# Constants in the identity's load, row 0 of the queries ahead, table loads behind the inverse sums' copy, feed-forward in two waits

## Chip, cores and metric

One Trainium2 chip (trn2), all 8 cores, one launch, no communication between the cores. The time is the device time of the slowest core in microseconds. Batch entry b runs on cores 2b and 2b+1; both compute the whole of its first three layers, and each computes its own 128 of the 256 token rows of the last one.

## What is computed

Four transformer layers in a row on x (4 x 256 x 128, float32), with a shared context ctx (4 x 256 x 128). Cut to what matters:

```
# L0: 16 heads of 8, causal self-attention, then cross-attention on the context
energy  = Q @ K.T                                   # per head
lengths = sum(energy[:, :, 0, :] != 0, axis=-1)      # nonzero energies of query row 0
energy  = where(cols >= lengths, -inf, energy)       # (and above the diagonal, in self-attention)
z       = softmax(energy / sqrt(8)) @ V * mask
x1 = LN(x + z); x2 = LN(x1 + cross(x1, ctx)); x = LN(x2 + fc2(relu(fc1(x2))))

# L1: 16 heads, temperature sqrt(128), additive biases (16 x 256 x 256) in both attentions
out = LN(x + self(x)); out = LN(out + cross(x, ctx))
x   = LN(out + relu(relu(out @ W1 + b1) @ W2 + b2))  # W1: 128 x 512, W2: 512 x 128

# L2: 8 heads of 16, cross-attention, then a recurrence over the 256 tokens, 64 states
x = x + cross(LN(x), LN(ctx));  U = (LN(x) @ W_in.T + b_in) @ Bmat
s_t = silu(s_(t-1) @ A.T) + u_t;  x = x + states @ Cmat + mod

# L3: 16 heads of 8, masked self- and cross-attention
x = LN(x + self(x)); x = LN(x + cross(x, ctx)); x = LN(x + gelu(x @ W1 + b1) @ W2 + b2)
```

## The kernel before, in words

Each core holds 256 tokens as two tiles of 128; a tile is a lane (0, 1). The kernel has three parts: phase 1 (L0, L1, L2 up to the recurrence's input), the recurrence as 14 rounds over three stretches of tokens, and phase 3 (L3, one tile).

**Planner.** `Plan` writes the order of phase 1 and phase 3 by hand-tuned strings and an internal clock (`Clock`). Its items are *scores*, *turn* and *values* of a group of four heads, and *steps*: single products and vector work of a lane (`Step`). Every engine walks through the same list and takes its own part. A step waits for its lane's count `after`: the step before it, `k - 1`, but `k - 2` for `ff1 1`, which has the same input as `ff1 0`. `OTHERS` names steps of the other lane that must be done too. Strings `FILLERS1` and `FILLERS3` give the number of fillers that TensorE runs ahead of each item: matmuls of 384 bf16 columns on zeros whose result nobody reads (`keep_warm`, L785).

**A group of heads.** TensorE writes scores into two banks (L838; masks and length masks by matmul ahead, L819 and L832), VectorE takes minus the maximum (L1224; with bias L1219), ScalarE takes exp with the row sums (L1119), TensorE turns the probabilities (L856), ScalarE and VectorE copy them (L1132, L1234), TensorE multiplies them with the values into `mixed` (L876). After a job's last group: `invert` (VectorE, reciprocal of the sums), `spread` (TensorE turns it, L900; ScalarE copies it to `inverse_rows`, L1153), `normalize` (VectorE, `mixed` times `inverse_rows` to ZT, L1421), then the projection.

**Start.** SyncE issues all loads in a row (L714): x, ident, blocks (128 x 10), the first three L0 weights, diagonal and iota, context, the other L0 weights, cols (128 x 10), qk_biases (128 x 6), masks and so on. VectorE first waits for blocks and makes three small `q_scales` of them (L1519). The order is turn X (both lanes), project k (both), project q of lane 0, `lengths l0s`, then the scores. `place_queries` scales the q product into four blocks (L1293), and for tile 0 of L0S and L0C writes then, from that result, `q_row0`: 16 columns a row block, query row 0 of each head (L1296). TensorE multiplies `q_row0` with the keys (L895, a product of 256 columns). VectorE first casts ident and diagonal to bf16 (L1389, L1390), marks the nonzeros (L1392), sums them (L1393) and writes `length_mask` (L1394).

**Feed-forward of L1 and L3.** `ff1 0` and `ff1 1` are two products each (L895), each followed on ScalarE by two activations into `hidden` (L1162), ReLU in L1, GELU in L3. `ff2` waits for all four chunks of `hidden`, multiplies them in one accumulation (L895, eight matmul records), and VectorE adds bias or residual (L1447 in L1, L1312 in L3) and goes on to the layer norm. Of a layer norm, GpSimd computes the reciprocal root (L771, L775).

**Tables.** ScalarE has one set of functions loaded at a time. It uses exp first; behind its copy in the last turn of a phase it runs a one-column activation of the set that comes next, SiLU in phase 1 and GELU in phase 3, which brings the load with it (L1179), and one of exp in phase 3 (L1184).

## Time and profile before

| | |
|---|---|
| median of 3 runs | 255.67 us (254.54 to 255.77) |
| profiled execution | 255.08 us; span of its slowest core (7) 251.8 us |
| spans of the 8 cores | 250.1 to 251.8 us |
| busy, share of the span | TensorE 90%, its weight loads 59%, VectorE 58%, ScalarE 58%, GpSimd 8% |
| chain that ended last | TensorE 52%, VectorE 17%, ScalarE 17%, issue 7%, GpSimd 3%, DMA 2% |
| loads | 14.8 MB, in the first fifth of the span |

Times are microseconds from the span's start. A row of the order of time gives start, duration, engine (PE TensorE, PEld its weight load, DVE VectorE, ACT ScalarE, POOL GpSimd, SPq SyncE's issue), line, operation, tile written and tiles read, and in brackets how long the engine stood idle before it and what ended that. L numbers are lines of the kernel before. TensorE's busy share counts fillers.

### The profile page before, as it was taken

The page shows a single profiled execution, that of the slowest core. Times are in us where ns is not written, and L with a number is a line of the kernel's source. Part 1 is how long each engine was busy: PE and PEld are TensorE (multiplying, and loading weights), DVE is VectorE, ACT ScalarE, POOL GpSimd, SP SyncE. Part 2 cuts the span into 40 slices and gives each one's busy share as a digit, 9 for nine tenths or more (in the row PEclk, how much of TensorE's full clock was granted, in tenths as well). Part 3 has the DMA queues.
Part 4 walks back from the last instruction along what each step waited for, and adds up shares of the span by engine and source line. Part 5 has one row for each costly group of instructions (what it writes and reads, how often), then busy time and mean ns, then how long its engine had stood idle before and what let it go on. Part 6 is the DMA issues. An engine that isn't in the chain of part 4 may idle for free.

```text
span 251.8 us, 5785 instructions; the slowest of 8 cores (250.1 to 251.8 us)
## 1 busy us (share of the span) xinstructions
PE 226.1 (90%) x2109; PEld 147.9 (59%) x2109; DVE 146.7 (58%) x525; ACT 145.5 (58%) x524; POOL 20.3 (8%) x60
## 2 busy tenths in 40 slices
PE   8789999989999889889999999899989989988892
PEld 4456666556656456566666666565569656646551
DVE  2355568667686767657756957645530576456532
ACT  2156576157787395578776832276449658329630
POOL 7000011100021101000000213110200000000011
PEclk9999999999999999999999999999999999999997
DMA  4999999910000000000000000000000000000000
GB/s 82 310 301 253 327 346 341 336 70 3 0 4 3 1 0 3 0 3 1 4 0 3 0 3 3 0 4 0 3 0 3 0 0 3 1 0 4 3 0 20
DMA packets 3777, 15.32 MB, mean 61 GB/s; under 512 B 800, under 2 KB 2464, under 8 KB 2848
## 3 DMA queue, kind: packets, MB, share of 16 engines
q1 hardware_dynamic: 3744, 14.89, 19.2%
q8 instruction: 19, 0.31, 0.6%
q14 instruction: 14, 0.11, 0.2%
HBM read 14.82 MB, written 0.07 MB: 59 GB/s over the span
## 4 chain that ended last, share of the span: by engine, by line
PE 52%; DVE 17%; ACT 17%; issue 7%; POOL 3%; DMA 2%; SPq 0%; POOLq 0%; ACTq 0%; DVEq 0%
ACT probs L1119 11%; PE scores L838 11%; PE turned L856 10%; PE mixed L876 7%; PE chain_ps L895 6%; PE scores L895 4%; DVE minus_max L1224 3%; PE turned L785 3%; DVE probs L1219 3%; ACT probs_t L1132 3%; DMA w_l<-in_w_l 2%; POOL rstd L775 2%; PE scores L1011 2%; PE turned L1013 2%; PE scores L824 1%
## 5 line engine op out<-in xcount | busy, mean ns | idle before, releaser
L1119 ACT ACTIVATE probs<-probs,minus_max 128x256 f32<-128x256 f32 x96 | 47.5, 496 | 24.3 <-DVE minus_max L1219 24.3
L856 PE MATMUL turned<-ident,probs 128*128 128x128 f32 x336 | 47.4, 279 | 5.4 <-ACT probs L1119 4.9
L1119 ACT ACTIVATE probs<-scores,minus_max 128x256 f32<-128x256 f32 (+1 forms) x80 | 35.1, 458 | 28.4 <-DVE minus_max L1224 28.4
L785 PE MATMUL turned<-filler 128*128 128x384 bf16 x220 | 47.1, 339 | 1.2 <-POOL filler L748 1.2
L856 PEld LDWEIGHTS turned<-ident,probs 128*128 128x128 f32 x336 | 36.3, 141 | 15.9 <-issue 11.0
L1132 ACT ACTIVATE probs_t<-turned 128x512 f32<-128x512 f32 (+1 forms) x57 | 31.1, 573 | 9.0 <-PE turned L856 8.9
L1224 DVE TENSOR_REDUCE minus_max<-scores 128x2 f32<-128x512 f32 (+1 forms) x40 | 23.3, 631 | 15.6 <-PE scores L838 15.5
L1234 DVE COPY probs_t<-turned 128x512 f32<-128x512 f32 (+1 forms) x31 | 20.8, 672 | 16.9 <-PE turned L856 16.8
L785 PEld LDWEIGHTS turned<-filler 128*128 128x128 bf16 x220 | 21.6, 103 | 14.9 <-issue 5.4
L1219 DVE CUSTOM_DVE_ANT_0 probs<-scores,bias 128x256 f32<-128x256 f32 x64 | 23.2, 421 | 11.3 <-PE scores L838 11.2
L771 POOL TENSOR_TENSOR variance<-moments,eps 128x1 f32<-128x1 f32 x21 | 4.1, 194 | 226.2 <-DVE moments L1249 226.2
L838 PE MATMUL scores<-x_keys,queries 32*128 32x256 f32 (+1 forms) x160 | 19.2, 372 | 0.0
L1119 ACT ACTIVATION_READ_ACCUMULATOR probs<-probs,minus_max 128x1 f32 x96 | 17.9, 187 | 0.0
L1119 ACT ACTIVATION_READ_ACCUMULATOR probs<-scores,minus_max 128x1 f32 x80 | 16.8, 211 | 0.0
L876 PE MATMUL mixed<-probs_t,x_values 128*32 128x128 f32 x288 | 13.6, 280 | 2.0 <-ACT probs_t L1132 1.0
L838 PEld LDWEIGHTS scores<-x_keys,queries 32*128 32x128 f32 x160 | 12.4, 185 | 4.6 <-issue 3.7
L1219 DVE CUSTOM_DVE_ANT_0 probs<-scores,added 128x256 f32<-128x256 f32 x32 | 11.5, 420 | 4.3 <-PE scores L838 4.3
L785 PE MATMUL mixed<-filler 128*128 128x384 bf16 x65 | 13.6, 327 | 0.0
L876 PEld LDWEIGHTS mixed<-probs_t,x_values 128*32 128x32 f32 x288 | 7.3, 108 | 8.6 <-ACT probs_t L1132 4.6
L775 POOL TENSOR_TENSOR rstd<-variance,minus_half 128x1 f32<-128x1 f32 x21 | 11.5, 549 | 1.6
L876 PE MATMUL mixed<-probs_t,values_l0c 128*32 128x128 f32 x192 | 9.0, 279 | 2.3 <-ACT probs_t L1132 1.8
L1013 PE MATMUL turned<-filler 128*64 128x224 bf16 x42 | 10.2, 259 | 0.0
(226 smaller groups left out, 315.2 us busy)
## 6 DMA issues: line engine op xcount, KB each, us to landing
bias<-in_bias SPq DMA_DIRECT2D x4, 2048.0 KB, 30.9
w_l<-in_w_l SPq DMA_DIRECT2D x2, 1024.0 KB, 14.5
rows<-in_rows SPq DMA_DIRECT2D x1, 1728.0 KB, 14.2
rows<-in_rows SPq DMA_DIRECT2D x1, 448.0 KB, 6.0
w_l<-in_w_l SPq DMA_DIRECT2D x1, 384.0 KB, 13.9
w_l<-in_w_l SPq DMA_DIRECT2D x1, 320.0 KB, 5.7
w_l<-in_w_l SPq DMA_DIRECT2D x1, 192.0 KB, 5.9
w<-in_w SPq DMA_DIRECT2D x1, 192.0 KB, 16.9
```

Of the source, the lines that this page charges most:

```text
L775: pool.tensor_tensor(rstd[st.lane][:, :], variance[st.lane][:, :], minus_half[:, :], ALU.pow)\
L785: pe.matmul(warm_bank[bank], filler[:, 0:P], filler[:, :], start=bank != MIXED_BANK, stop=True, skip_group_check=True)
L838: last = pe.matmul(scores[:, bank + u, v * S:v * S + seen], queries[a, s][rows_of, j, :], keys[a][rows_of, 0:seen], start=(v == 0 and not ...
L856: last = pe.transpose(turned[:, half, q * S + c * P:q * S + (c + 1) * P], probs[gi % 2][:, 2 * half + q, c * P:(c + 1) * P], ident[:, :])
L876: last = pe.matmul(mixed[SPREAD * pos:SPREAD * (pos + 1), 0:P], tile_values(a, c)[:, at:at + SPREAD], probs_t[gi % 2][:, pos * S + c * P:p ...
L895: return pe.matmul(out[:, at:at + width], lhs, rhs, start=start, stop=stop)
L1013: pe.matmul(turned[0:NS, 0, 0:SCAN_FILLER], filler[:, 0:NS], filler[:, 0:SCAN_FILLER], start=True, stop=True)
L1119: last = act.activation(probs[gi % 2][:, pos, 0:seen], src, ACT.Exp, bias=minus_max_of(a, s, m, slice(pos, pos + 1)), scale=-1.0 if a.adde ...
L1132: act.activation(kept_part(probs_t[gi % 2][:, part * 512:(part + 1) * 512], a, s), kept_part(turned[:, part, :], a, s), ACT.Copy).then_inc ...
L1219: last = dve.tensor_tensor_reduce(probs[par][:, pos, :], src[:, pos, :], added_l3[a] if a.bias is None else pair_bias[a.bias, s][:, m, pos ...
L1224: last = dve.tensor_reduce(minus_max_of(a, s, m, half), src[:, half, :], axis=AX.X, op=ALU.max, negate=True)
L1234: dve.tensor_copy(kept_part(probs_t[gi % 2][:, 512:1024], a, s), kept_part(turned[:, 1, :], a, s))\
```

## The change

Five edits:

1. ident's load carries 26 more columns: the three scales (4 + 4 + 2, multiplied on the host) and `row0_scales` (16). blocks, its load, its semaphore and the three VectorE products go. The q/k biases become 6 more columns of cols, and their load goes.
2. For tile 0 of L0S and L0C, `q_row0` is written first, straight from the product's bank, with a semaphore of its own, `row0_ready`, for which the lengths' product waits instead of the query step. The scaled queries follow.
3. The two casts come ahead of VectorE's wait for the lengths' product.
4. The one-column activation that brings the table moves from behind the last turn's copy to behind the last `spread` step's copy, in both phases.
5. `ff2` waits for the step before its last one (`after` = k - 2), multiplies two chunks, then waits for k - 1 and multiplies the other two.

Fillers, in the planner's strings: ahead of turn X of lane 0, 5 becomes 4; ahead of project k of lane 0, 4 becomes 5; ahead of `lengths l0s`, 6 becomes 2; ahead of the first scores, 9 becomes 10; in L1 ahead of `ff2` of lane 0, 5 becomes 1, and ahead of turn X2 of lane 1, 10 becomes 11; in L3 ahead of the last attention projection, 3 becomes 1, and ahead of `ff2`, 5 becomes 1.

```diff
-        self.after = self.k - (2 if name.startswith("ff1 1") else 1)
+        self.after = self.k - (2 if self.what == "ff2" or name.startswith("ff1 1") else 1)
...
         for other in OTHERS.get((name, lane), []):
-            if other[1] != lane:
+            if other[1] != lane and not (name == "lengths l0s" and self.done[other].of_q):
...
-        cols = sb("cols", [P, len(COLS)])
+        cols = sb("cols", [P, len(COLS) + len(BIASED)])
+        qk_biases = cols[:, len(COLS):]
...
-        ident = sb("ident", [P, P])
+        ident_in = sb("ident_in", [P, P + 4 + 4 + 2 + 16])
+        ident = ident_in[:, 0:P]
+        row0_scales = ident_in[:, P + 10:P + 26]
...
-            load("ident", ident[:, :], t["ident"])
-            load("blocks", blocks_in[:, :], t["blocks"])
+            load("ident", ident_in[:, :], t["ident"])
...
-            load("cols", qk_biases[:, :], t["qk_biases"])
...
                 elif w == "lengths":
+                    pe.wait_ge(row0_ready, 1 + a.lengths)
                     last = product(0, S, q_row0[:, :], keys[a][:, :])
...
                     for f in range(FC):
+                        if f == FC // 2:
+                            steps_done({st.lane: st.k - 1})
                         last = product(0, P, hidden[:, s, f, :], weight(a.layer, "ff2")[:, f * P:(f + 1) * P],
...
-                    if (plan.jobs[n], m) == last_group:
-                        act.activation(unused[:, :], ones[:, 0:1], ACT.Silu if ph == 1 else ACT.Gelu)
                 elif kind == "step":
                     lane_step(n)
+                    if n.what == "spread" and n.job == len(plan.jobs) - 1:
+                        act.activation(unused[:, :], ones[:, 0:1], ACT.Silu if ph == 1 else ACT.Gelu)
...
+                if a.lengths is not None and st.tile == 0:
+                    dve.tensor_tensor(q_row0[:, :].rearrange("p (i k) -> p i k", i=4)[:, :, 0:4],
+                                      step_bank(st)[:, 0:1].unsqueeze(1).to_broadcast([P, 4, 4]),
+                                      row0_scales.rearrange("p (i j) -> p i j", i=4), ALU.mult)\
+                        .then_inc(row0_ready, 1)
...
-                if a.lengths is not None and st.tile == 0:
-                    link(last)
-                    last = dve.tensor_tensor(q_row0[:, :].rearrange("p (i k) -> p i k", i=4)[:, :, 0:4],
-                                             out[:, :, 0:1].rearrange("p j o -> p o j").to_broadcast([P, 4, 4]),
-                                             row_blocks.unsqueeze(2).to_broadcast([P, 4, 4]), ALU.mult)
...
+                if st.name == "lengths l0s":
+                    need("consts")
+                    dve.tensor_copy(ident16[:, :], ident).then_inc(consts_cast, 1)
+                    dve.tensor_copy(diagonal[:, :], diagonal_in[:, :]).then_inc(consts_cast, 1)
                 if st.on_pe:
                     dve.wait_ge(sig[f"product_ready{st.lane}"], st.product)
...
-            need("blocks")
-            for (blocks, scale), scales in q_scales.items():
-                last = dve.tensor_scalar(scales[:, :], block_rows[blocks], scale, None, ALU.mult)
-            link(last)
+            need("ident")
```

## Rows read from the trace of the kernel before

**Rows 1.** The list of cores: span, and mean granted TensorE clock.
```profile
core 0: 250.1 us, clock 0.995
core 1: 251.2 us, clock 0.995
...
core 7: 251.8 us, clock 0.994
```

**Rows 2.** Core 7 in order of time: start us, us, engine, line, operation, [idle].
```profile
8.13 0.46 PE L895 MATMUL scores<-XT,w_l 128*128 128x128 f32 x2 [1.03 <-DMA w_l<-in_w_l]
...
11.10 1.63 PE L785 MATMUL turned<-filler 128*128 128x384 bf16 x9
...
11.58 0.41 DVE L1392 TENSOR_SCALAR nonzero<-chain_ps 128x256 bf16<-128x256 f32 x1
...
12.49 0.35 DVE L1394 TENSOR_SCALAR length_mask<-added,lengths 128x256 bf16<-128x256 f32 x1
...
12.94 0.38 PE L819 MATMUL scores<-diagonal,ident 128*128 128x256 bf16 x2 [0.21 <-issue]
```

**Rows 3.** Order of time: core 0's first scores; core 1's fillers, first scores.
```profile
11.24 0.38 PE L819 MATMUL scores<-diagonal,ident 128*128 128x256 bf16 x2 [0.21 <-issue]
...
5.00 1.68 PE L785 MATMUL turned<-filler 128*128 128x384 bf16 x5 [0.62 <-DMA ident<-in_ident]
...
12.27 0.38 PE L819 MATMUL scores<-diagonal,ident 128*128 128x256 bf16 x2 [0.21 <-issue]
```

**Rows 4.** Core 7's chain of waits, start: start us, us, what.
```profile
1.64 0.42 SPq L714
...
2.10 5.89 DMA w_l<-in_w_l
...
9.55 0.70 DVE queries L1293
...
10.27 0.19 DVE q_row L1296
...
10.60 0.67 PE chain_ps L895 x2
```

**Rows 5.** Core 7 in order of time, L1's feed-forward, lane 0.
```profile
150.50 0.63 ACT L1162 ACTIVATE hidden<-chain_ps,cols 128x128 f32<-128x128 f32 x2
...
151.18 1.16 PE L895 MATMUL scores<-w_l,hidden 128*128 128x128 f32 x8
...
151.82 0.37 DVE L1253 SCALAR_TENSOR_TENSOR centred<-Z,moments,rows 128x128 f32<-128x128 f32 x1
...
152.38 0.29 DVE L1447 TENSOR_TENSOR Z<-scores,rows 128x128 f32<-128x128 f32 x1 [0.18 <-PE scores L895]
```

**Rows 6.** Core 7 in order of time, end of phase 1.
```profile
179.62 0.38 DVE L1253 SCALAR_TENSOR_TENSOR centred<-X,moments,rows 128x128 f32<-128x128 f32 x1
...
180.02 0.29 DVE L1421 TENSOR_TENSOR ZT<-mixed,inverse_rows 128x128 f32<-128x128 f32 x1
```

**Rows 7.** Core 7 in order of time, end of phase 3.
```profile
237.73 0.60 ACT L1132 ACTIVATE probs_t<-turned 128x512 f32<-128x512 f32 x1 [1.32 <-PE turned L856]
...
238.34 1.28 ACT L1179 ACT_TABLE_LOAD   x1
...
240.04 0.29 DVE L1421 TENSOR_TENSOR ZT<-mixed,inverse_rows 128x128 f32<-128x128 f32 x1 [1.18 <-ACT inverse_rows L1153]
```

**Rows 8.** Core 7 in order of time, the feed-forward of phase 3.
```profile
243.78 0.71 PE L895 MATMUL chain_ps<-ZT,w_l 128*128 128x128 f32 x4
...
245.73 1.16 PE L895 MATMUL scores<-w_l,hidden 128*128 128x128 f32 x8
```

**Rows 9.** Core 7, a stretch: busy by engine, granted clock, DMA share, GB/s.
```profile
3.00:3.50 0.50, 0.50 (x3) 0.22 (x2) 0.00 (x0) 0.00 (x0) 0.50 (x1) 1.00 1.63 27
```

**Rows 10.** Core 7 in order of time, same steps behind L1S.
```profile
145.99 0.60 ACT L1132 ACTIVATE probs_t<-turned 128x512 f32<-128x512 f32 x1 [1.32 <-PE turned L856]
...
147.92 0.29 DVE L1421 TENSOR_TENSOR ZT<-mixed,inverse_rows 128x128 f32<-128x128 f32 x1 [0.54 <-PE mixed L876]
```

More of the change, by code:

```diff
@@ L589, in build @@
         context_attentions = (L0C, L1C, L2A, L3C)
-        q_scales = {(a.blocks, a.scale): sb(f"q_scales{i}", [P, a.blocks]) for i, a in enumerate((L0S, L1S, L2A))}
-        qk_biases = sb("qk_biases", [P, len(BIASED)])
+        q_scales = {(a.blocks, a.scale): ident_in[:, P + 4 * i:P + 4 * i + a.blocks] for i, a in enumerate((L0S, L1S, L2A))}
         x_keys = sb("x_keys", [P, S])
@@ L642, in build @@
         chain_ps = pb("chain_ps", [P, 512])
-        loaded = {k: sem(f"loaded_{k}") for k in ("x", "ident", "l0", "l0_rest", "cols", "blocks", "consts", "context", "rows0", "masks", "masks3",
+        loaded = {k: sem(f"loaded_{k}") for k in ("x", "ident", "l0", "l0_rest", "cols", "consts", "context", "rows0", "masks", "masks3",
                                                   "rows", "l1", "l2", "l3", "bias10", "bias11", "bias00", "bias01")}
@@ L660, in build @@
         root_ready = sem("root_ready")
+        row0_ready = sem("row0_ready")
         step_z, step_h, step_state = sem("step_z"), sem("step_h"), sem("step_state")
@@ L977, in tensor_phase @@
                         .then_inc(count_ready, 1)
-        LOADS = {"x": 16, "ident": 16, "l0": 16, "l0_rest": 16, "cols": 2 * 16, "blocks": 16, "consts": 2 * 16, "context": 16, "rows0": 16,
+        LOADS = {"x": 16, "ident": 16, "l0": 16, "l0_rest": 16, "cols": 16, "consts": 2 * 16, "context": 16, "rows0": 16,
                  "masks": 16, "masks3": 4 * 16, "rows": 16, "l1": 16, "l2": 2 * 16, "l3": 16, "bias10": 16, "bias11": 16,
@@ L1101, in scalar_phase @@
         def scalar_phase(act, ph, plan, sig, need):
-            last_group = plan.jobs[-1], plan.jobs[-1][0].groups - 1
             def core_exp(n, m):
@@ L1384, in vector_phase @@
                 elif w == "lengths":
-                    need("ident")
-                    need("consts")
-                    if a is L0S:
-                        dve.tensor_copy(ident16[:, :], ident[:, :]).then_inc(consts_cast, 1)
-                        dve.tensor_copy(diagonal[:, :], diagonal_in[:, :]).then_inc(consts_cast, 1)
                     link(dve.tensor_scalar(nonzero[:, :], bank[:, 0:S], 0.0, None, ALU.not_equal))
@@ L1588, in _host_arrays @@
     p, k = np.arange(P), np.arange(S)
-    shared["ident"] = np.eye(P, dtype=np.float32)
     shared["iota"] = np.tile(k.astype(np.float32), (P, 1))
-    shared["blocks"] = np.concatenate([(p // ROW_TILE)[:, None] == np.arange(4)] + [
-        (p % ROW_TILE // (ROW_TILE // n))[:, None] == np.arange(n) for n in (4, 2)], 1).astype(np.float32)
-    shared["qk_biases"] = np.stack([by_bias[n].reshape(P) for n in BIASED], 1)
+    rows_of_block = ((p // ROW_TILE)[:, None] == np.arange(4)).astype(np.float32)
+    scaled = [((p % ROW_TILE // (ROW_TILE // a.blocks))[:, None] == np.arange(a.blocks)) * np.float32(a.scale)
+              for a in (L0S, L1S, L2A)]
+    shared["ident"] = np.concatenate([np.eye(P)] + scaled + [
+        (rows_of_block[:, :, None] * scaled[0][:, None, :]).reshape(P, 16)], 1).astype(np.float32)
+    shared["cols"] = np.concatenate([shared["cols"], np.stack([by_bias[n].reshape(P) for n in BIASED], 1)], 1)
     shared["diagonal"] = np.where(p[None, :] > p[:, None], np.float32(MASKED), np.float32(0))
```

8 lines of the change are left out of this document (3 added, 5 removed).

## Prediction

> **What bounds the kernel now.** I read four views in this order. First the list of cores: the kernel's time is that of the slowest core, and core 7 spans 251.8 us where core 0 spans 250.1 us [rows 1]. Then the start of the scores on several cores: core 7 begins its first group at 12.94 us [rows 2], core 0 at 11.24 and core 1 at 12.27 us [rows 3]. Take the spans less those starts: 238.9, 238.9 and 238.9 us. So a microsecond lost or won ahead of the first scores is lost or won whole, on whichever core, and the slowest core is the one whose inputs came last. Third, the chain of waits: its first 13 us are one queue issue, one load, and then a strictly serial hand-over of TensorE, VectorE, TensorE, VectorE [rows 4]. Fourth, the order of time at the three other places touched: the end of the L1 feed-forward [rows 5], the end of phase 1 [rows 6] and the end of phase 3 [rows 7, 8]. TensorE is busy 90% of the span, but much of it is fillers, so a shorter wait counts wherever its successor has nothing else queued.
>
> The sum is made against the profiled execution, 255.08 us (span 251.8 us and 3.3 us around it). The three timed runs are 254.54, 255.67 and 255.77 us; with the profiled one their mean is 255.27 us, 0.2 us above it, and I state the forecast at that level.
>
> **The start, loads.** SyncE issues one load every 0.46 us: the load of the blocks at 1.64 us, that of the L0 weights at 2.10 us, landing at 7.99 us [rows 4]; the first projection starts at 8.13 us after 1.03 us of waiting for it [rows 2]. Without the blocks' load the weights are issued 0.46 us earlier. Every load behind them moves ahead too, by 0.46 us and, behind the second small load that goes (the q/k biases), by twice that; nothing on core 7 waits for a load after the weights. Identity rows grow from 512 to 616 bytes, which I price at nothing up to 0.1 us: core 1 did wait 0.62 us for the identity [rows 3]. What the landing does is unknown: nothing at all if the memory sets it, more than 0.46 us if the small load itself stood in the way. On core 7 the 16 engines show a share of 1.63 at 27 GB/s in the half microsecond in which the blocks' load was under way [rows 9], which speaks for some of the latter. I take 0.46 us, between 0 and 0.9. The Trainium skill, DMA: Bandwidth & Descriptors, Specifications, says that transfers under 512 bytes cost a read-modify-write; both removed loads have rows of 40 and 24 bytes. The trace agrees so far that little was moved at a full share; by this rule the weights would land earlier by more than the issue step.
>
> The fillers ahead of the two turns go from 5 to 4 and those behind them from 4 to 5. On a core that is bound there and not by the weights the first is worth 0.34 us at the low clock (1.68 us for five [rows 3]) and the second costs 0.18 us (1.63 us for nine [rows 2]): 0.16 us won. So core 7's gain ends where such cores stand: core 1, whose first scores stand 0.67 us ahead of core 7's, keeps 0.16 us of its own. This leaves room for 0.46 us.
>
> **The start, row 0.** Now VectorE scales the queries from 9.55 us (0.70 us), then writes q_row at 10.27 us (0.19 us), and the lengths' product starts at 10.60 us [rows 4]. Placed ahead, q_row is written from 9.55 us, out of the bank instead of SBUF; I keep its 0.19 us, for it is as small as before (16 elements), with 0.29 us, the price of a full 128x128 read out of a bank [rows 6], as the other end. The product starts 0.72 us earlier, at 9.88 us, and ends at 10.55 us. The queries are now written beside it, from 9.70 to 10.40 us. The two casts follow there; they used to stand between the product's end (11.27 us) and the count of nonzeros (11.58 us [rows 2]), so both take 0.31 us at most, and now they are ahead of the wait. The count starts at about 10.70 us: 0.88 us earlier. What follows on VectorE is unchanged, so the first scores start at 12.06 us instead of 12.94 us. The cover to watch is the fillers: ten instead of nine begin 0.50 us into the product (10.38 us), and at 0.16 us each the next matmul may follow at 12.0 us, just inside. If the last filler must drain (1.63 us for nine, 1.79 for ten) and TensorE then pays the 0.21 us of issue that its row shows [rows 2], it is 12.38 us, and the gain 0.56 us. I take 0.88 us, as in the rows before the drain was covered too. The queries' own successor, the scores, is later than their end in either case. The second length product (L0C) hangs on keys and not on q_row: nothing.
>
> **Feed-forward in two waits.** The second linear layer is eight matmuls, 1.16 us; four take 0.71 us [rows 8]. With the first four done while ScalarE still makes hidden chunks 2 and 3, 0.45 us of TensorE leaves the path. In phase 3, lane 0 is alone and VectorE idles for the product, so 0.45 us is won whole; the first four need 0.45 us in the 0.5 us that the second half of ScalarE's work takes, and the fillers ahead go from 5 to 1 to make that room. In L1, lane 0: ScalarE ends at 151.13, TensorE starts at 151.18 and VectorE takes the product at 152.38 us, but it was on lane 1's centring until 152.19 us [rows 5]. So of 0.45 us only 0.18 us counts: VectorE becomes the wait. Lane 1's layer does not wait for hidden at all, since it is queued behind lane 0's turn, and its bank is that of its own ff1 product, whose release it still awaits first: nothing. The eleventh filler ahead of lane 1's turn fills what the layer left: nothing.
>
> **Tables behind the spread copy.** At the end of phase 3 ScalarE loads the table for 1.28 us from 238.34 us, and the copy of the inverse sums waits behind it; VectorE's ZT comes at 240.04 us, 2.31 us after ScalarE's last kept half began (237.73 us) [rows 7]. L1S has the same steps with no load between: from 145.99 to 147.92 us, 1.93 us [rows 10]. There the last mixed matmul is what ZT waits for. The difference, 0.38 us, is the gain; the other 0.9 us of the load was hidden by the mixed matmuls already. Two fillers fewer ahead of the projection keep TensorE free for it. At the end of phase 1 the load stands alike, but VectorE's centring of lane 0 runs from 179.62 to 180.00 us and ZT starts at 180.02 us [rows 6]. It would have waited there anyway: nothing. The load moves by the copy's 0.3 us in both places, and ScalarE's next step comes over a microsecond after its new end: free.
>
> **Sum.** 0.46 + 0.88 + 0.18 + 0 + 0.38 + 0.45 = 2.35 us. 255.08 - 2.35 = 252.73 us, at the level of the four executions 252.9 us.
>
> **Rivals.**
> (A) The weights do not land earlier, or another load or the turns gate the slowest core: the 0.46 us shrinks to 0 or 0.16 us, 253.3 us. For it: on core 7 the weights took 5.89 us, so the issue is a small part. Against it: no row shows an engine that queued work between issue and first bytes.
> (B) The small load was itself in the way: core 7 falls to the level of core 1 less 0.16 us, that is 0.83 us instead of 0.46, and the drain behind it gives a little more: 252.4 us.
> (C) The covers are thinner than I take them: the fillers bind at the start (0.56 us), q_row costs 0.29 us, and each two-part layer pays a second wait of about 0.2 us. The sum falls to 1.2 us or less: 254.1 us or more. For it: TensorE's 0.21 us of issue behind fillers.
> (D) The clock. Cutting fillers (in all 3 fewer at the start, 3 in L1, 6 in the tail) lets TensorE's granted clock fall. A filler takes 0.34 us ahead of the turns and 0.18 us behind the lengths' product [rows 3, 2], so TensorE starts at the lower of its two levels, 1.2 GHz, and has 2.4 GHz later. The place is the gap behind the queries' product, where two instead of six fillers stand: if the clock fell there and the 3.5 us of TensorE's work from the product through the first two score groups took twice as long, that is +3.5 us against the 2.35 us won: about 256.4 us, slower. It decides from 2.35 us of doubled work. Against it: the granted clock is 0.994 on core 7 over the span [rows 1], and its 1.03 us of idleness ahead of 8.13 us [rows 2] was followed by fillers at 0.18 us. The Trainium skill, TensorE: Matmul & The Clock Gate, Part 1, says that the throttled state is the default and activity releases it, which is this rival's rule; the trace so far shows no fall.
>
> **Chances.** Forecast 0.57, A 0.16, B 0.12, C 0.11, D 0.04. The range reaches from B less the spread of single runs to beyond A: 251.9 to 254.2 us. A measurement of this kernel tells about 0.5% (1.3 us, so below 254.4 us) from no change. The forecast, A and B lie below that; C is split. Faster 0.88, same 0.09, slower 0.03.
>
> **What would show it.** In the changed profile the lengths' product should start some 0.3 us after the queries' product ends, the first scores 3.9 us behind the first projection (now 4.81 us), ZT of phase 3 1.93 us behind the last kept half, the last layer's second half 0.7 us long, and L1's product taken right behind lane 1's centring. Span less first scores should be 237.9 us. I am wrong if that rest is still 238.9 us, if the first scores follow the fillers by 0.2 us, or if any stretch ahead of the output shows a granted clock below 1.

## The result, and the profile after

| | before | after |
|---|---|---|
| median of the runs made together | 255.10 us (254.41 to 255.77, 4 runs) | 251.91 us (251.19 to 252.85, 4 runs) |
| ratio | | 0.9879, 95% interval 0.9843 to 0.9915 |
| profiled execution | 255.08 us, slowest span 251.8 | 251.20 us, slowest span 249.1 |
| spans of the 8 cores | 250.1 to 251.8, mean 250.84 | 247.6 to 249.1, mean 248.48 |

Faster by 1.2%, at the fast end of the forecast range (251.9 to 254.2 us). In the list of cores none stands out after the change; the slowest is core 2, where it was core 7 [rows 1].

The page after the change. TensorE's share is the same with fewer instructions; the small transfers (rows under 512 bytes) are down from 800 to 512 packets, 144 for each load that went:

```profile
PE 223.1 (90%) x2097; PEld 146.4 (59%) x2097; DVE 144.9 (58%) x522; ACT 145.4 (58%) x524; POOL 20.3 (8%) x60
...
DMA packets 3489, 15.33 MB, mean 62 GB/s; under 512 B 512, under 2 KB 2176, under 8 KB 2560
```

**The start,** slowest core (2) in order of time; it answers to [rows 2 to 4]:

```profile
7.12 0.46 PE L894 MATMUL scores<-XT,w_l 128*128 128x128 f32 x2 [0.25 <-DMA w_l<-in_w_l]
...
8.57 0.17 DVE L1288 TENSOR_TENSOR q_row<-scores,ident_in 128x16 f32<-128x16 f32 x1 [8.57 <-PE scores L894]
8.66 0.68 DVE L1298 TENSOR_TENSOR queries<-scores,ident_in 128x512 f32<-128x512 f32 x1
...
8.89 0.67 PE L894 MATMUL chain_ps<-x_keys,q_row 128*128 128x256 f32 x2
...
9.26 0.22 DVE L1339 CAST ident<-ident_in 128x128 bf16<-128x128 f32 x1
...
9.40 1.79 PE L784 MATMUL turned<-filler 128*128 128x384 bf16 x10
9.60 0.42 DVE L1390 TENSOR_SCALAR nonzero<-chain_ps 128x256 bf16<-128x256 f32 x1
...
11.03 0.38 PE L818 MATMUL scores<-diagonal,ident 128*128 128x256 bf16 x2
```

The row of queries is written 0.32 us before the lengths' product, the scaled queries beside it, the casts are done when the count of nonzeros starts. From the first projection to the first scores are 3.91 us, where core 7 took 4.81 us before.

**The other three places,** same core and view; they answer to [rows 5], [rows 6], [rows 7] and [rows 8]:

```profile
148.58 0.63 ACT L1162 ACTIVATE hidden<-chain_ps,cols 128x128 f32<-128x128 f32 x2
...
148.74 1.23 PE L894 MATMUL scores<-w_l,hidden 128*128 128x128 f32 x8
...
149.91 0.37 DVE L1253 SCALAR_TENSOR_TENSOR centred<-Z,moments,rows 128x128 f32<-128x128 f32 x1
...
150.21 0.28 DVE L1445 TENSOR_TENSOR Z<-scores,rows 128x128 f32<-128x128 f32 x1
...
175.52 0.60 ACT L1132 ACTIVATE probs_t<-turned 128x512 f32<-128x512 f32 x1 [1.41 <-PE turned L855]
...
177.44 0.38 DVE L1253 SCALAR_TENSOR_TENSOR centred<-X,moments,rows 128x128 f32<-128x128 f32 x1
...
177.73 0.28 DVE L1419 TENSOR_TENSOR ZT<-mixed,inverse_rows 128x128 f32<-128x128 f32 x1
...
235.44 0.60 ACT L1132 ACTIVATE probs_t<-turned 128x512 f32<-128x512 f32 x1 [1.32 <-PE turned L855]
...
236.28 1.28 ACT L1181 ACT_TABLE_LOAD   x1
...
237.37 0.29 DVE L1419 TENSOR_TENSOR ZT<-mixed,inverse_rows 128x128 f32<-128x128 f32 x1 [0.80 <-PE mixed L875]
...
242.38 0.62 ACT L1162 ACTIVATE hidden<-scores,cols 128x128 f32<-128x128 f32 x2
...
242.55 1.23 PE L894 MATMUL scores<-w_l,hidden 128*128 128x128 f32 x8
...
243.81 0.29 DVE L1312 TENSOR_TENSOR Z<-scores,R 128x128 f32<-128x128 f32 x1 [3.12 <-PE scores L894]
```

In L1 the product's eight matmuls start 0.47 us before ScalarE ends, and VectorE takes them right behind the centring, with no wait in brackets. In phase 3 the matmuls start at 242.55, again inside ScalarE's work (to 243.00), and the sum follows 0.81 us behind ScalarE's end instead of 1.25. ZT of phase 3 stands 1.93 us behind the start of the last kept half (235.44) and waits for the mixed matmuls. The end of phase 1 isn't as forecast: ZT stands 2.21 us behind that start, where 2.31 us seemed fixed.

**Where the time went.** The distances between anchors are the same on all eight cores within some 0.1 us, so their means settle tenths that whole times can't. The anchors are starts in the order of time:

| from, to | before | after | won |
|---|---|---|---|
| first projection's start | 7.08 | 6.61 | 0.47 |
| to the first scores | 4.77 | 3.86 | 0.91 |
| to the sum behind ff2, L1, lane 0 | 139.43 | 139.22 | 0.21 |
| to lane 1's ZT, end of phase 1 | 27.64 | 27.54 | 0.10 |
| to phase 3's table load | 18.63 | 18.61 | 0.02 |
| to phase 3's ZT | 41.39 | 41.03 | 0.36 |
| to the sum behind ff2, phase 3 | 6.89 | 6.44 | 0.45 |
| to the output's write | 1.77 | 1.77 | 0 |
| to the span's end | 3.24 | 3.39 | -0.15 |
| mean span | 250.84 | 248.48 | 2.36 |

Span less first scores is 237.8 to 238.2 us on the eight cores (forecast 237.9). All rows but the first and the last but one are fixed from core to core. The first scatters: it runs from 5.89 to 7.12 us over the cores after the change, and from 6.18 to 8.13 us before. And 251.20 less 249.1 leaves 2.1 us outside the slowest core's span, where before 3.3 us lay: 1.2 us that no step of the prediction speaks of.

### The profile page after: what moved, and what is told of

It reads as the page before. It is cut to its first block, busy times and chain, and to the rows that moved or that the text cites. A ratio compares the mean times of both kernels' runs of the same rounds, so it can differ in the third digit from the quotient of the medians.

```text
span 249.1 us, 5756 instructions; the slowest of 8 cores (247.6 to 249.1 us)
## 1 busy us (share of the span) xinstructions
PE 223.1 (90%) x2097; PEld 146.4 (59%) x2097; DVE 144.9 (58%) x522; ACT 145.4 (58%) x524; POOL 20.3 (8%) x60
## 4 chain that ended last, share of the span: by engine, by line
PE 51%; DVE 19%; ACT 15%; issue 8%; POOL 3%; DMA 2%; SPq 0%; POOLq 0%; ACTq 0%; DVEq 0%
ACT probs L1119 11%; PE scores L837 11%; PE turned L855 10%; PE mixed L875 8%; PE chain_ps L894 6%; DVE minus_max L1224 3%; PE scores L894 3%; DVE probs L1219 3%; PE turned L784 2%; DMA w_l<-in_w_l 2%; ACT probs_t L1132 2%; POOL rstd L774 2%; PE scores L1013 2%; PE turned L1015 2%; DVE stats L1247 2%
## 5 line engine op out<-in xcount | busy, mean ns | idle before, releaser
L855 PE MATMUL turned<-ident_in,probs 128*128 128x128 f32 x336 | 47.4, 279 | 5.4 <-ACT probs L1119 4.9
L784 PE MATMUL turned<-filler 128*128 128x384 bf16 x208 | 44.2, 334 | 2.0 <-POOL filler L747 1.2
L855 PEld LDWEIGHTS turned<-ident_in,probs 128*128 128x128 f32 x336 | 36.3, 141 | 15.9 <-issue 11.0
L784 PEld LDWEIGHTS turned<-filler 128*128 128x128 bf16 x208 | 20.1, 102 | 14.8 <-issue 5.8
```

What stands on the lines that cost most here:

```text
L784: pe.matmul(warm_bank[bank], filler[:, 0:P], filler[:, :], start=bank != MIXED_BANK, stop=True, skip_group_check=True)
L855: last = pe.transpose(turned[:, half, q * S + c * P:q * S + (c + 1) * P], probs[gi % 2][:, 2 * half + q, c * P:(c + 1) * P], ident[:, :])
```

## The experiments

The theory: row 0 ahead, the casts, the tables and the two waits are each worth what the stages show; the loads' step is worth nothing or is scatter. The rival was that the loads do pay. All "mean first projection" figures below are means over the eight cores of one profile.

**The changed kernel again, and the small loads.** `all` is the change as it is.

> The changed kernel, unaltered, for the others of this series to stand beside. All theories: ratio to the kernel before near 0.988, first scores 3.84 to 3.91 us behind the first projection, span less first scores 237.8 to 238.2 us. The mean over the 8 cores of the first projection's start should be near 6.6 us (7.08 us before).

`small_loads_back` issues two loads of the old sizes at the old places into a tile that nobody reads:

```diff
             load("ident", ident_in[:, :], t["ident"])
+            sp.dma_start(small_in[:, 0:10], t["blocks"]).then_inc(loaded["small"], 16)
...
             load("cols", cols[:, :], t["cols"])
+            sp.dma_start(small_in[:, 10:16], t["qk_biases"]).then_inc(loaded["small"], 16)
```

> The changed kernel with two small loads back in their old places (128 rows of 40 bytes ahead of the L0 weights, 128 rows of 24 bytes behind cols); nothing reads them. Theory 1, the issue step: the weights are issued 0.46 us later and land that much later, so the mean start of the first projection goes up by at most 0.46 us (less on cores that the turns gate), and the time by about 0.5 us. Theory 2, the small load stands in the way of the weights: the mean start goes up by 0.46 us and the slowest core's by 0.8 to 1.2 us, the time by about 1 us. Theory 3, the landing is the memory's and not the issue's: no move, within 0.2 us. Everything behind the first projection is unchanged.

`small_load_behind` puts only the first of the two back, behind the L0 weights' load:

```diff
             load("l0", w_sb["l0"][:, 0:3 * P], t["w_l0"][:, 0:3 * P])
+            sp.dma_start(small_in[:, 0:10], t["blocks"]).then_inc(loaded["small"], 16)
```

> The changed kernel with the one small load of 128 rows of 40 bytes put behind the L0 weights instead of ahead of them; nothing reads it. The weights are issued as early as in the change (1.64 us). Theory 1, the issue step: time and starts as in the changed kernel, within 0.2 us. Theory 2, the small load takes the engines' time wherever it stands near the weights: the slowest core's first projection 0.3 us or more later than in the changed kernel. Theory 3: no move.

`weights_on_act` lets ScalarE issue the weights' load as its first instruction, so that they don't stand behind x and ident:

```diff
-            load("l0", w_sb["l0"][:, 0:3 * P], t["w_l0"][:, 0:3 * P])
...
             need = needing(act)
+            act.dma_start(w_sb["l0"][:, 0:3 * P], t["w_l0"][:, 0:3 * P]).then_inc(loaded["l0"], 16)
             act.wait_ge(consts_made, CONSTS_MADE)
```

> The changed kernel with the L0 weights' load issued from ScalarE at its start instead of third on SyncE: issued at about 0.75 us instead of 1.64 us, and the loads behind it 0.46 us earlier too. Theory 1, the issue step: the weights land up to 0.9 us earlier, no core waits for them, and the first projection starts where the turns let it, 5.9 to 6.7 us: the slowest core gains 0.4 to 0.6 us, the time 0.5 us against the changed kernel. Theory 2: the same gain or more. Theory 3, landing is the memory's: less than 0.2 us. A rival: the weights' 192 KB now flow beside x and ident, which land later, so the turns start later and the time is the same or up to 0.4 us longer.

| | median, us | ratio to before | mean span of a core | mean first projection |
|---|---|---|---|---|
| all | 251.79 (6 runs) | 0.9878 [0.9847, 0.9910] | 248.58 | 6.62 |
| small_loads_back | 251.51 (6) | 0.9868 [0.9840, 0.9896] | 248.52 | 7.09 |
| small_load_behind | 252.48 (6) | 0.9886 [0.9850, 0.9922] | 248.57 | 6.72 |
| weights_on_act | 251.41 (6) | 0.9879 [0.9845, 0.9913] | 248.61 | 7.05 |

The mean span is over all runs, the last column over the one profiled. By time and by mean span the four kernels can't be told apart. With the weights on ScalarE's queue, x takes 3.2 us from issue to landing in its profile (mean of the cores, 2.1 to 2.3 us in all others), and the identity behind it 3.3 us, so the turns start later (the first at 5.83 us, mean of the cores, where `all` has 5.23), as its rival had it. With both loads back the cores' mean spans are what they were without (248.52 and 248.58 us, with some 0.4 us of play between two such means), so 0.46 us for every core isn't there. The times alone (means 251.74 and 251.87 us) couldn't settle that, and the last column's 0.47 us is of the size by which single profiles scatter. The page of small_loads_back has the 800 small packets again:

```profile
DMA packets 3777, 15.33 MB, mean 61 GB/s; under 512 B 800, under 2 KB 2464, under 8 KB 2848
```

Its cores 5 and 7 in order of time show what the first projection waits for in place of the weights. Both wait for the identity, at nearly the same time, and neither waits for the weights:

```profile
5.21 1.44 PE L787 MATMUL turned<-filler 128*128 128x384 bf16 x4 [0.83 <-DMA ident_in<-in_ident]
...
6.44 0.42 PE L907 MATMUL chain_ps<-ident_in,X 128*128 128x128 f32 x1
...
8.47 0.58 PE L897 MATMUL scores<-XT,w_l 128*128 128x128 f32 x2
...
4.77 0.81 PE L787 MATMUL turned<-filler 128*128 128x384 bf16 x4 [0.51 <-DMA ident_in<-in_ident]
...
5.42 0.27 PE L907 MATMUL chain_ps<-ident_in,X 128*128 128x128 f32 x1
...
6.45 0.38 PE L897 MATMUL scores<-XT,w_l 128*128 128x128 f32 x2
```

The first three rows are core 5, the others core 7. Core 5 runs the same queue of four fillers, two turns and five fillers in 3.26 us (5.21 to 8.47) that core 7 runs in 1.68 us (4.77 to 6.45): TensorE is still at the lower of its two levels on the one and already at the higher on the other. The granted clock of the profile reads 1.00 throughout; the durations tell the level, 0.34 to 0.36 us a filler against 0.16 to 0.20. So the first projection stands behind the identity's landing, eleven queued instructions and the moment at which TensorE speeds up. I counted this over the eleven profiles that have the change's fillers ahead of it (88 cores, those of the experiments below included): on 10 cores the chain of waits goes through the weights' load, on 78 it doesn't, and on 28 the first turn still runs at the lower level (0.35 us or more instead of 0.27). The core whose first projection comes last in its profile is gated by the weights in 2 of the 11, and by the queue behind the identity in 9, in 8 of these at the lower level. The 2 are the two profiles of the change as it is: core 2 of the one above waited 0.25 us for the weights, core 4 of `all` 1.00 us.

The time from issue to landing, read on every core of all fourteen profiles, adds what these experiments don't separate. The identity is issued at 1.17 us in all of them, the weights at 2.10 us where the small load stands ahead of them and at 1.64 us where it doesn't (weights_on_act apart).

| profiles | identity's rows | identity, issue to landing (means of 8 cores) | cores with 3.0 us or more | weights landed at (means) |
|---|---|---|---|---|
| before, before_dead_code_cut | 512 B | 2.4 and 2.3 us | 4 of 16 | 6.3 and 5.6 us |
| small_loads_back | 616 B | 3.2 us | 6 of 8 | 5.8 us |
| the nine others with the weights' load whole and next behind the identity | 616 B | 2.7 to 3.0 us | 37 of 72 | 5.0 to 5.6 us |

(The other two, weights_on_act and weights_split, have 3.3 and 2.7 us for the identity.) So the weights did land earlier without the small load, by about the 0.46 us of the issue step. But the identity, whose rows the change makes longer, landed some 0.5 us later, and the first turn waits for it. No run takes the longer rows back alone: that they are the reason, and that they eat what the earlier weights give, is likely from these profiles and not shown.

**Parts undone.** These and fillers_old below are single runs: row0_behind 251.29 us, tables_old 251.39, ff2_one_wait 251.95, casts_behind 252.91, fillers_old 252.95. `all` itself runs from 251.10 to 252.83 us, so they are read by their stages. `row0_behind` writes `q_row0` behind the scaled queries, still from the bank and still with its own semaphore:

```diff
-                if a.lengths is not None and st.tile == 0:
-                    dve.tensor_tensor(q_row0...)  .then_inc(row0_ready, 1)
                     last = dve.tensor_tensor(out, product, scales, ALU.mult)
+                if a.lengths is not None and st.tile == 0:
+                    dve.tensor_tensor(q_row0...)  .then_inc(row0_ready, 1)
```

> The changed kernel with row 0 of the queries written behind the scaled queries again (still straight from the bank). The series before showed 3.1 us of time outside the slowest core's span for the kernel before and 2.1 to 2.2 us for the changed one, with or without the small loads; so each run of this series is read for that too. Theory of the prediction: the lengths' product starts 0.72 us later, and the first scores 4.55 us behind the first projection instead of 3.84 to 3.91. Rival, fillers bind: less than 0.5 us is lost. Outside the span: 2.1 to 2.2 us if the order of VectorE's work at the start has nothing to do with it, 3.1 us if it has.

Its slowest core (1) in order of time:

```profile
7.65 0.49 PE L894 MATMUL scores<-XT,w_l 128*128 128x128 f32 x2
...
8.28 0.69 DVE L1293 TENSOR_TENSOR queries<-scores,ident_in 128x512 f32<-128x512 f32 x1 [8.28 <-PE scores L894]
8.89 0.16 DVE L1295 TENSOR_TENSOR q_row<-scores,ident_in 128x16 f32<-128x16 f32 x1
...
9.20 0.67 PE L894 MATMUL chain_ps<-x_keys,q_row 128*128 128x256 f32 x2 [0.73 <-DVE q_row L1295]
```

From the queries' product (7.65) to the lengths' product are 1.55 us, where the change has 0.95 and before had 1.65. So the order is worth 0.60 us, not the 0.72 us expected, and 0.10 us comes from `q_row0` reading the bank: it starts at 8.89, ahead of the queries' listed end (8.97), where before it started 0.02 us behind it [rows 4]. Its time says nothing of this: its cores had an early first projection (mean 6.27 us).

`casts_behind` puts the two casts back behind the wait for the lengths' product:

```diff
                 elif w == "lengths":
+                    if a is L0S:
+                        need("consts")
+                        dve.tensor_copy(ident16[:, :], ident).then_inc(consts_cast, 1)
+                        dve.tensor_copy(diagonal[:, :], diagonal_in[:, :]).then_inc(consts_cast, 1)
```

> The changed kernel with the two casts behind the wait for the lengths' product again. Theory of the prediction: the count of nonzeros starts about 0.28 us later and the first scores with it, 4.1 us behind the first projection instead of 3.84 to 3.91. Rival, the ten fillers bind the first scores already: 0.1 us or less.

Core 0 in order of time:

```profile
9.18 0.67 PE L894 MATMUL chain_ps<-x_keys,q_row 128*128 128x256 f32 x2
...
9.89 0.23 DVE L1387 CAST ident<-ident_in 128x128 bf16<-128x128 f32 x1 [0.26 <-PE chain_ps L894]
...
10.17 0.42 DVE L1390 TENSOR_SCALAR nonzero<-chain_ps 128x256 bf16<-128x256 f32 x1
...
11.53 0.38 PE L818 MATMUL scores<-diagonal,ident 128*128 128x256 bf16 x2
```

From the lengths' product to the first scores are 2.35 us, as before (2.34 from 10.60 to 12.94 us in [rows 2, 4]), and 2.13 us with the casts ahead (mean of `all`). The casts are worth 0.21 us, though they hold the count up by 0.28 us (9.89 to 10.17). The rest goes to the ten fillers: from the count of nonzeros to the first scores are 1.36 us here (10.17 to 11.53) and before (11.58 to 12.94 in [rows 2]), and 1.42 us in the change (means of the cores), so the fillers bind there by 0.06 us.

`tables_old` runs the one-column activation behind the last turn's copies again, `ff2_one_wait` gives `ff2` its single wait again:

```diff
 # tables_old
                         core_keep(n, m, 1)
+                    if n == len(plan.jobs) - 1 and m == plan.jobs[-1][0].groups - 1:
+                        act.activation(unused[:, :], ones[:, 0:1], ACT.Silu if ph == 1 else ACT.Gelu)
...
-                    if n.what == "spread" and n.job == len(plan.jobs) - 1:
-                        act.activation(unused[:, :], ones[:, 0:1], ACT.Silu if ph == 1 else ACT.Gelu)
 # ff2_one_wait
-        self.after = self.k - (2 if self.what == "ff2" or name.startswith("ff1 1") else 1)
+        self.after = self.k - (2 if name.startswith("ff1 1") else 1)
...
-                        if f == FC // 2:
-                            steps_done({st.lane: st.k - 1})
```

> The changed kernel with the one-column activation that brings the table back behind the last turn's copy, in both phases. Theory of the prediction: in phase 3 ZT comes 0.38 us later (2.31 us behind the last kept half's start), in phase 1 no later than now. Rival, from the changed kernel's trace, where ZT of phase 1 starts 2.21 us behind the kept half and not 2.31: the load cost 0.10 us in phase 1 also, and it comes back. Outside the span: 2.1 to 2.2 us, or 3.1 us if the place of the table loads sets it.

> The changed kernel with the second feed-forward layer behind one wait again, fillers as in the change. Theory of the prediction: phase 3 loses 0.45 us from the projection's sum to the last layer's sum (6.44 becomes 6.89 us behind ZT), L1 loses 0.18 us at lane 0 (the product's sum comes 139.4 us behind the first scores instead of 139.2). Rival, a second wait costs TensorE time: less than 0.45 us comes back. Outside the span: 2.1 to 2.2 us, or 3.1 us if the feed-forward has to do with it.

tables_old, core 5, in order of time, the ends of phase 1 and phase 3:

```profile
175.51 0.60 ACT L1132 ACTIVATE probs_t<-turned 128x512 f32<-128x512 f32 x1 [1.41 <-PE turned L855]
...
177.42 0.37 DVE L1252 SCALAR_TENSOR_TENSOR centred<-X,moments,rows 128x128 f32<-128x128 f32 x1
...
177.53 0.26 ACT L1153 ACTIVATE inverse_rows<-chain_ps 128x128 f32<-128x128 f32 x1
...
177.82 0.29 DVE L1418 TENSOR_TENSOR ZT<-mixed,inverse_rows 128x128 f32<-128x128 f32 x1
...
235.54 0.60 ACT L1132 ACTIVATE probs_t<-turned 128x512 f32<-128x512 f32 x1 [1.32 <-PE turned L855]
...
237.85 0.29 DVE L1418 TENSOR_TENSOR ZT<-mixed,inverse_rows 128x128 f32<-128x128 f32 x1 [1.18 <-ACT inverse_rows L1153]
```

ZT stands 2.31 us behind the last kept half in both places, 0.10 and 0.38 us later than in the change (2.21 and 1.93 us). At the end of phase 1 the centring runs to 177.79, and ZT starts at 177.82 us: that looks like VectorE's queue, but the inverse sums' copy behind the table load ends at the same 177.79 us. With the copy early, as in the change, ZT starts at 177.73 us on core 2, where the centring is listed to 177.82 us: the next instruction begins 0.09 us before its predecessor's listed end. All else is as in the change.

ff2_one_wait, core 1, in order of time, L1 and phase 3:

```profile
149.63 1.16 PE L894 MATMUL scores<-w_l,hidden 128*128 128x128 f32 x8 [0.63 <-ACT hidden L1160]
...
150.83 0.29 DVE L1443 TENSOR_TENSOR Z<-scores,rows 128x128 f32<-128x128 f32 x1 [0.18 <-PE scores L894]
...
243.75 1.16 PE L894 MATMUL scores<-w_l,hidden 128*128 128x128 f32 x8 [0.63 <-ACT hidden L1160]
244.94 0.29 DVE L1310 TENSOR_TENSOR Z<-scores,R 128x128 f32<-128x128 f32 x1 [3.57 <-PE scores L894]
```

VectorE waits 0.18 us for the product in L1 again, as in [rows 5]. Over the eight cores the stage up to L1's sum is 0.22 us longer than in `all`, and that from phase 3's ZT to the sum is 6.88 us (6.44 in the change). No core shows a price for the second wait.

**The fillers.** `fillers_old` keeps all five edits with the numbers of fillers of before in every place:

```diff
-"405002a011004
+"5040069011004
...
-010201b2"
+010205a2"
...
-1c201")
+3c205")
```

> The changed kernel with the fillers' counts of the kernel before in both strings. Theory: fillers fill waits, so cutting them was needed where a wait got shorter. The lengths' product would wait for six fillers instead of two: 0.3 to 0.4 us later. Ahead of the last layer five fillers reach into the first half's time: up to 0.3 us of the 0.45 us lost. Ahead of L3's last projection, three instead of one: 0.1 us or nothing. The first projection on a core that the turns gate: 0.16 us later. Together 0.6 to 0.9 us. Outside the span: 2.1 to 2.2 us, or 3.1 us if the length of TensorE's code sets it.

Its slowest core (2) in order of time:

```profile
8.36 0.49 PE L894 MATMUL scores<-XT,w_l 128*128 128x128 f32 x2
...
9.66 0.59 PE L894 MATMUL chain_ps<-x_keys,q_row 128*128 128x256 f32 x2
...
10.09 1.63 PE L784 MATMUL turned<-filler 128*128 128x384 bf16 x9
...
11.66 0.38 PE L818 MATMUL scores<-diagonal,ident 128*128 128x256 bf16 x2
```

Six fillers hold the lengths' product back: 1.30 us behind the queries' product instead of 0.95, 0.35 us lost. The first scores follow in 2.00 us instead of 2.13. Of these 0.13 us, 0.06 us is the tenth filler (1.37 us from the count to the first scores instead of 1.42); the rest lies between the product's start and the count (0.63 us instead of 0.71), and its cause is open. So 0.22 us is lost at the first scores. In phase 3 five fillers ahead of `ff2` cost 0.20 us of the 0.45 (6.64 us from ZT to the sum). So cutting fillers is a condition of the gain and not a detail of it: 0.22 + 0.20 us. What had not been expected is the tail. From the output's write to the span's end it takes 4.5 to 5.1 us where `all` takes 3.3 us (mean of the cores). Its page and SyncE's own waits differ from the change's in a row each: 15 packets of instructions, and the last wait is for DVEq. After the change they read:

```profile
q14 instruction: 14, 0.11, 0.2%
```

```profile
SPq L539 <- PEq L539: 0.6, 1, 0.6
```

**Code that never runs.** TensorE's program holds a branch, not taken with these inputs, that redoes the recurrence one token at a time. `dead_code_added` lengthens only that branch, by 12 fillers; `before_dead_code_cut` shortens it in the kernel before, by 12 of its 256 rounds.

```diff
 # dead_code_added
+                keep_warm(pe, TURNED_BANK, 12)
                 for r in range(S):
 # before_dead_code_cut
-                for r in range(S):
+                for r in range(S - 12):
```

> The changed kernel with 12 fillers more on TensorE inside the branch that is never taken (the recurrence step by step). Nothing that is executed changes. The kernel with the old fillers, whose TensorE code is longer by the same number, ended its span 4.7 to 5.0 us behind the start of the last VectorE instruction instead of 3.3, and had one instruction packet more. Theory, placement of code: the tail changes here too, to about 4.7 us from the last VectorE instruction to the span's end, and the time is 1.2 to 1.5 us longer than the changed kernel's, with every stage before it the same. Rival, it was what the executed fillers did: the tail stays at 3.3 us and the time at 251.8 us.

> The kernel before with 12 steps fewer on TensorE inside the branch that is never taken; nothing that is executed changes (if the branch were taken, the result would be incomplete; it is not taken for these inputs). Theory, placement of code: the 3.1 us outside the slowest core's span become 2.1 to 2.2 us as in the changed kernel, and the time goes down by 1.0 us with the same spans. Rival: the 1.0 us belongs to one of the edits themselves, and the time outside the span stays at 2.8 to 3.4 us.

dead_code_added, core 0: a line of its page, a line of SyncE's own waits, and the last row of its chain of waits (start us, us, what):

```profile
q14 instruction: 15, 0.12, 0.2%
```

```profile
SPq L539 <- DVEq L539: 0.5, 1, 0.5
```

```profile
247.75 0.35 DVE O L1275
```

Nothing that runs differs from the change (2097 matmuls on its page, as there), and every stage up to the output is the same; the span ends 4.95 us behind the output's start (252.7 less 247.75), on the eight cores 4.8 to 5.4 us, where the mean is 3.30 us in `all`. One packet of instructions more was fetched (15), and at the end SyncE meets VectorE's queue last and not TensorE's. The wait is VectorE's on all eight cores, and fillers_old has both signs too: its TensorE program is longer than the change's by 12 fillers as well, though there they run. Time: 253.09 us (8 runs), ratio to before 0.9931 [0.9904, 0.9957], mean 253.29 against 251.87 us of `all`: 1.4 us for code that isn't run. Cutting in the kernel before did nothing: 254.64 us, ratio 0.9999 [0.9970, 1.0027], 3.15 us outside the span as before, so that theory of the 1.0 us outside the span found no support. That a late fetch of instructions makes the tail is read from the one packet more; which instruction of which engine would be late was not tried.

**A version that might beat the change.** `weights_split` loads keys', queries' and values' weights of L0S by themselves, keys first:

```diff
-            load("l0", w_sb["l0"][:, 0:3 * P], t["w_l0"][:, 0:3 * P])
+            load("l0", w_sb["l0"][:, P:2 * P], t["w_l0"][:, P:2 * P])
+            load("l0_q", w_sb["l0"][:, 0:P], t["w_l0"][:, 0:P])
             load("consts", diagonal_in[:, :], t["diagonal"])
             load("consts", iota, t["iota"])
+            load("l0_v", w_sb["l0"][:, 2 * P:3 * P], t["w_l0"][:, 2 * P:3 * P])
```

> The changed kernel with the first load of L0 weights in three: the key weights (64 KB) third on SyncE, the query weights behind them, the value weights behind iota. In all profiles so far about half the cores waited for the 192 KB at the first projection. Theory, the first projection waits for bytes: it comes 0.3 to 0.8 us earlier on those cores, the slowest core gains about 0.5 us, and the time is 251.3 us against 251.8. Rival, what is late is the engines' first packets behind the identity, whatever their number: no gain, and the query weights, issued 0.47 us later, become the wait: up to 0.5 us longer.

251.40 us (250.77 to 252.49, 6 runs), ratio 0.9873 [0.9836, 0.9910], against 0.9878 [0.9847, 0.9910] of the change: no difference that can be told. No core waits for weights in its profile, but the slowest still begins its projection at 7.70 us, behind identity, turns and fillers. The half of the cores that its expectation starts from was too many: by the count above it is 10 of 88.

## Why the prediction held in most stages and failed in its first term

The forecast of 2.35 us stands against 3.04 us (mean time of the kernel before over 23 runs 254.91 us, of `all` over 6 runs 251.87 us). Of these, 2.07 us is the slowest core's span (251.76 to 249.69 us) and 0.97 us lies outside it. In parts, by the prediction's own steps:

- **The start, loads** (0.46 us, taken between 0 and 0.9): this step failed, in its path and not in its landing. Both loads put back leave the mean spans where they are, 248.52 against 248.58 us, with some 0.4 us of play. Of the mean span's fall over all runs, from 250.62 to 248.58 us, 0.91 and 1.14 us are the fixed stages, and nothing that can be told (-0.01 us) is left for all that comes ahead of the first projection. The weights did land earlier, but the prediction followed core 7, which waited for them, and took that for the rule; two of the eight cores did so before. And it put the identity's longer rows at nothing to 0.1 us, where the identity landed some 0.5 us later in the profiles with these rows; their share is not shown. Rival A comes nearest, in its second half: in 9 of 11 profiles the turns gate the last core, though not in the two of the change as it is. Rival B finds no support: with the small load in the way or behind, the first projection moves within the scatter of single profiles, and the stretch of [rows 9] that spoke for it has the weights' load under way too (issued at 2.10 us). The Trainium skill (DMA: Bandwidth & Descriptors, Specifications) says that transfers under 512 bytes cost a read-modify-write; 288 of them fewer made no gain here that the runs can show.
- **The fillers ahead of the turns** (0.16 us on cores bound there): not settled. On cores that wait for nothing the first turn starts at 5.45 us after the change and at 5.77 before, the 0.32 us of one filler at the lower level. But what is left of that at the first projection is less than the scatter that the moment of TensorE's speeding up makes.
- **The start, row 0** (0.88 us): 0.91 us. The lengths' product starts 0.70 us earlier (forecast 0.72), of which 0.60 us is the order, 0.10 us the read from the bank without the link to the queries; the casts bring the count of nonzeros another 0.28 us forward, where the sum had 0.16 us (0.88 less 0.72). `q_row0` takes 0.17 us from the bank, not the 0.29 us of the far end. The ten fillers bind by 0.06 us, where the sum had them just inside; the casts' larger share pays for that.
- **L1's feed-forward** (0.18 us): 0.21 us, with VectorE as the wait that comes next, as said.
- **The table of phase 1** (0): 0.10 us. The step took the centring's end (180.00 us [rows 6]) for the earliest start; the copy of the inverse sums ended at the same moment, and once it is early the overlap of 0.09 us between two instructions of VectorE's queue becomes usable. tables_old gives the 0.10 us back.
- **The table of phase 3** (0.38 us): 0.36 us by the stages, 0.38 us by tables_old. ZT stands 1.93 us behind the last kept half, as L1S's row said [rows 10].
- **Phase 3's feed-forward** (0.45 us): 0.45 us, and no second wait is to be seen.
- **Around the span**: the sum was made against 3.3 us that were taken as fixed. Over the timed runs it is 3.15 us before and 2.18 us in `all`, 0.97 us that no step foresaw. It more than makes up for the 0.46 us. Without it the change would stand near 252.8 us; with it the time is 251.91 us, just inside the range's lower end of 251.9. So that the time is as low as that is luck and no merit of the prediction.

Rival C: its first part holds for 0.06 us, its two others don't. Rival D: after the change the granted clock reads 1.00 in every stretch up to the output, core 2, by stretches (the first and the last of six):

```profile
6.00:12.00 6.00, 5.47 (x40) 3.29 (x37) 2.57 (x9) 0.93 (x4) 0.00 (x0) 1.00 0.97 263
...
228.00:245.00 17.00, 14.35 (x140) 9.42 (x139) 8.00 (x32) 8.84 (x27) 0.93 (x4) 1.00 0.01 2
```

The columns are those of [rows 9]. Since that reading is 1.00 during the low level at the start too, the durations have to decide, and behind the first projection they agree: ten fillers take 1.79 us. But a slow level did cost time, ahead of the first projection and in kernels with the fillers of before too: in before_dead_code_cut the last core begins it at 8.37 us with its first turn at 0.42 us.

**What stays open.** Where the 1.0 us outside the span comes from. The loads back (2.16 us outside), row 0 behind (2.09), the tables (2.09), the single wait (2.15), the casts behind (2.21) and the fillers of before (1.95) each leave it near 2.1 us, so it isn't one of these alone, and less code that isn't run in the kernel before leaves 3.15 us. Not tried: VectorE's three products of scales with their wait for the blocks, which the change takes away at the very start of that engine's program, and the second length product's order. Open too is the identity's later landing: a run with the change's order and rows of 512 bytes would settle it.

## What to carry to other kernels

Before a load's issue step is priced, ask on every core what its first product waits for, and not on the slowest one alone; here two of eight waited for that load, and the slowest core of the next run was another. A load that grows is a term of its own, above all when more cores wait for it than for the one that comes earlier. Stage distances between fixed anchors settle 0.1 us where medians of the whole have an interval of 0.6%, so forecast and test by stages, and compare what is left over, the start, the tail and the time around the span, by itself. A wait that seems to be covered by a queue can have a second releaser at the same moment: look at what else ends there before it is priced at nothing. And when code grows, look at the span's end as well.

## What had not been expected of the hardware

- Code that is never run cost 1.4 us: 12 matmuls in a branch not taken, one instruction packet more (15 for 14), and a tail of 4.8 to 5.4 us in place of 3.3.
- Two programs that differ in small loads, order and fillers have 3.15 and 2.18 us between the slowest core's span and the time.
- With the same queue of instructions TensorE speeds up at different moments: the eleven instructions ahead of the first projection take 1.68 us on one core and 3.26 us on another of the same run, with a granted clock of 1.00 shown on both.
- On VectorE an instruction in the same queue starts some 0.09 us ahead of its predecessor's listed end, where nothing else holds it.
